# Another order of work in the x rounds of an eight-core attention and FFN kernel

## What was changed

The up-projection, split into an outer part (banks 7 and 4) and an inner part (banks 5 and 6), moves to the head of a round. The query turn and the key norm stand behind the first x piece, the turn of the round before behind the second, the key projection and the query norm (now of round r - 2, before of r - 3) behind the third. The first bound is made in the last round, ahead of its fourth piece. VectorE, ScalarE and GpSimd get orders to match: VectorE's `norm` and `turned` are cut into parts, and the query rotation stands between them; GpSimd sets the columns of ones in two parts. The first attention steps are interleaved anew with what is left of rounds 6 and 7. No arithmetic is added or removed.

```diff
@@ -341,6 +341,7 @@
+                def ones(name, lo, hi):
+                    p.memset(ap3(zt, lo * P, [[S, P], [P, hi - lo]]), 1.0).then_inc(pool1, 1)
+                    c.up("pool1", name)
+
+                p.wait_ge(pe1, c("pe1", "T", NCH - 2))
+                ones("z", 0, 28)
+                qsquare(6)
                 p.wait_ge(pe1, c("pe1", "T", NCH - 1))
-                p.memset(ap3(zt, 0, [[S, P], [P, 32]]), 1.0).then_inc(pool1, 1)
-                c.up("pool1", "z")
+                ones("z7", 28, 32)
+                ksquare(7)
 
                 w3 = ap3(wuvf, 0, [[1024, P], [P, 8], [1, P]])
...
-                qsquare(6)
-                ksquare(7)
                 qsquare(7)
 
                 for n in range(32):
@@ -564,6 +570,7 @@
                 def turn(r):
 
                     e.wait_ge(dve1, c("dve1", "z", r))
+                    e.wait_ge(dve1, c("dve1", "krope", r))
...
-                def uq(r):
-                    e.wait_ge(dve1, c("dve1", "kr", r))
+                def uq_outer(r):
+                    e.wait_ge(dve1, c("dve1", "cqT", r))
                     if r:
                         e.wait_ge(dve1, c("dve1", "kred", r - 1))
-                    if r >= 2:
-                        e.wait_ge(dve1, c("dve1", "qred", r - 2))
-                    e.matmul(bank(7), cqT[:], wuqb[:, 1536:2048], start=True, stop=True)
-                    e.matmul(bank(4), cqT[:], wuqb[:, 0:512], start=True, stop=True)
+                    e.matmul(bank(7), cqT[:], wuqb[:, 1536:2048], start=True, stop=True).then_inc(pe1, 1)
+                    c.up("pe1", "uqr", r)
+                    if r:
+                        e.wait_ge(dve1, c("dve1", "qred", r - 1))
+                    else:
+                        e.wait_ge(dve1, c("dve1", "kr", 0))
+                        e.wait_ge(dve1, c("dve1", "zT", 0))
+                    e.matmul(bank(4), cqT[:], wuqb[:, 0:512], start=True, stop=True).then_inc(pe1, 1)
+                    c.up("pe1", "uq", r, 0)
+
+                def uq_inner(r):
+                    e.wait_ge(dve1, c("dve1", "cqT", r))
                     e.wait_ge(act1, c("act1", "kn", r))
                     for k in (1, 2):
-                        i = e.matmul(bank(4 + k), cqT[:], wuqb[:, k * 512:(k + 1) * 512], start=True, stop=True)
-                    i.then_inc(pe1, 1)
-                    c.up("pe1", "uq", r)
+                        e.matmul(bank(4 + k), cqT[:], wuqb[:, k * 512:(k + 1) * 512],
+                                 start=True, stop=True).then_inc(pe1, 1)
+                        c.up("pe1", "uq", r, k)
 
...
                 def qnorm(r):
                     e.wait_ge(*((act1, c("act1", "qsq", r)) if r < 6 else (pool1, c("pool1", "qsq", r))))
-                    if r < 6:
-                        e.wait_ge(dve1, c("dve1", "kr", r + 2))
-                    elif r == 6:
-                        e.wait_ge(act1, c("act1", "uq", 7, 0))
+                    if r < 7:
+                        e.wait_ge(dve1, c("dve1", "zT", r + 1))
+                        e.wait_ge(dve1, c("dve1", "kr", r + 1))
                     else:
...
                 def bound(b):
                     lo, hi = BOUNDS[b]
                     e.wait_ge(dve1, c("dve1", "bound", b))
-                    if b:
+                    if b == 0:
+                        e.wait_ge(dve1, c("dve1", "cqT", 6))
+                    else:
...
-                for r in range(NCH):
+                for r in range(6):
+                    if r >= 2:
+                        uq_inner(r - 2)
+                        uq_outer(r - 2)
                     main(r, 0)
-                    if r >= 2:
-                        uq(r - 2)
-                    main(r, 1)
-                    main(r, 2)
-                    if r >= 1:
-                        turn(r - 1)
-                    main(r, 3)
                     if r >= 2:
                         qturn(r - 2)
                         knorm(r - 2)
-                    if r >= 3:
-                        qnorm(r - 3)
+                    main(r, 1)
+                    if r >= 1:
+                        turn(r - 1)
+                    main(r, 2)
                     if r >= 1:
                         knope(r - 1)
+                    if r >= 2:
+                        qnorm(r - 2)
+                    main(r, 3)
+                uq_inner(4)
+                uq_outer(4)
+                main(6, 0)
+                knorm(4)
+                qturn(4)
+                main(6, 1)
+                turn(5)
+                main(6, 2)
+                knope(5)
+                qnorm(4)
+                main(6, 3)
+                uq_outer(5)
+                uq_inner(5)
+                main(7, 0)
+                qturn(5)
+                knorm(5)
+                main(7, 1)
+                turn(6)
+                main(7, 2)
+                knope(6)
+                bound(0)
+                qnorm(5)
+                main(7, 3)
+                uq_outer(6)
+                uq_inner(6)
...
                     elif p_.first:
                         e.wait_ge(pool1, c("pool1", "z"))
+                        e.wait_ge(dve1, c("dve1", "z", 7))
+                        e.wait_ge(dve1, c("dve1", "krope", 7))
+                    if p_.first and p_.n == 28:
+                        e.wait_ge(pool1, c("pool1", "z7"))
...
-                uq(6)
-                bound(0)
                 scores(0)
+                qturn(6)
+                knorm(6)
                 turn(7)
                 values(0)
-                qturn(6)
                 scores(1)
-                knorm(6)
                 scores(2)
                 knope(7)
-                qnorm(5)
                 values(1)
-                uq(7)
                 scores(3)
+                qnorm(6)
+                scores(4)
                 values(2)
-                scores(4)
+                uq_outer(7)
+                uq_inner(7)
+                scores(5)
+                scores(6)
+                values(3)
                 qturn(7)
-                values(3)
-                scores(5)
                 values(4)
+                values(5)
+                scores(7)
+                scores(8)
                 knorm(7)
-                scores(6)
-                values(5)
-                qnorm(6)
-                scores(7)
+                scores(9)
                 values(6)
-                scores(8)
                 values(7)
-                scores(9)
                 NP_ = len(PAIRS)
...
+                def scaled(r):
+                    if r:
+                        v.wait_ge(pe1, c("pe1", "T", r - 1))
                     v.wait_ge(act1, c("act1", "rstd", r))
-                    for k, o_ in enumerate(spots):
+                    for k, o_ in enumerate(spots(r)):
                         dst = zt[:, (4 * r + k) * P:(4 * r + k + 1) * P] if k < 4 else cqb[:]
                         done1(v.tensor_scalar(dst, ps[:, o_:o_ + P], mvA[:, 2 * k:2 * k + 1], mvA[:, 2 * k + 1:2 * k + 2],
                                               op0=ALU.subtract, op1=ALU.mult), *(("z", r) if k == 4 else ()))
 
-                def turned(r):
+                def zturned(r):
                     v.wait_ge(pe1, c("pe1", "T", r))
                     if r:
                         v.wait_ge(pe1, c("pe1", "kn", r - 1))
                     done1(v.tensor_copy(zT[:], bankb(4)[:, 0:512]), "zT", r)
...
+                def cqturned(r):
+                    v.wait_ge(pe1, c("pe1", "T", r))
                     if r:
-                        v.wait_ge(pe1, c("pe1", "uq", r - 1))
+                        v.wait_ge(pe1, c("pe1", "uqr", r - 1))
+                        for k in range(3):
+                            v.wait_ge(pe1, c("pe1", "uq", r - 1, k))
                     o_ = 2 * ((r % 2) * 1024 + 896)
                     done1(v.tensor_copy(cqT[:], psb[:, o_:o_ + P]), "cqT", r)
+
+                def krturned(r):
...
-                for r in range(1, NCH):
-                    norm(r - 1)
+                for r in range(1, 6):
+                    if r >= 2:
+                        cqturned(r - 2)
+                    if r >= 3:
+                        qred(r - 3)
+                    stats(r - 1)
+                    spreads(r - 1)
                     if r == 1:
                         wuq_scaled()
                     if r >= 2:
                         qrope(r - 2)
-                    turned(r - 1)
+                    scaled(r - 1)
                     if r >= 2:
                         qcopy(r - 2)
+                    krope(r - 1)
+                    if r >= 2:
                         kred(r - 2)
-                    if r >= 3:
-                        qred(r - 3)
+                    zturned(r - 1)
+                    krturned(r - 1)
+                cqturned(4)
+                qred(3)
+                stats(5)
+                spreads(5)
+                qrope(4)
+                scaled(5)
+                krope(5)
```

(129 more changed lines are left out.)

## What the kernel has to compute

```python
cq = layernorm(x @ w_dq) * gamma_q                 # x: (2, 4096, 2048), cq: 128 wide
q = cq @ w_uq                                      # 16 heads, 96 plain + 32 rotary
q_states = concat(q[:, :96], rope(q[:, 96:]))
ckv_kr = x @ w_dkv                                 # 128 + 64 wide
ckv = layernorm(ckv_kr[:, :128]) * gamma_kv
k_rope = rope(ckv_kr[:, 128:])
k_nope, v = split(ckv @ w_ukv)                     # 4 kv heads, 64 + 256
attn = softmax(causal(q_states @ concat(k_nope, k_rope).T / sqrt(128)))
x = layernorm(x + (attn @ v) @ w_o)
h = square(relu(bitlinear(x, w_up)))               # 8-bit activations, ternary weights
out = layernorm(x + bitlinear(h, w_down))
```

## Where the time went without the edit

| what | value |
|---|---|
| time, median of 2 runs | 1026.07 us (1025.95 to 1026.2) |
| profiled execution's own time | 1027.4 us |
| span of its slowest core | 1025.7 us |
| TensorE busy | 952.9 us (93%) |
| VectorE, ScalarE, GpSimd busy | 617.3, 485.8, 282.9 us |
| chain that ended last | PE 78%, DMA 9%, DVE 5%, issue 3% |

### One profiled run, no edit

How to read it: one execution, slowest core, us unless ns; L and a number is a source line. 1 busy time by engine, 2 the same in 40 slices (tenths; PEclk the granted TensorE clock), 3 DMA queues, 4 the chain that set the end, 5 groups by cost and what they waited for, 6 DMA issues and landing times.

```text
span 1025.7 us, 16432 instructions; the slowest of 8 cores (1020.1 to 1025.7 us)
## 1 busy us (share of the span) xinstructions
PE 952.9 (93%) x5376; PEld 479.0 (47%) x5376; DVE 617.3 (60%) x933; ACT 485.8 (47%) x482; POOL 282.9 (28%) x172
## 2 busy tenths in 40 slices
PE   1678868999999999999999999999999999999997
PEld 1566634444444444444444444444444444444444
DVE  1378864346766755327887855555557997543444
ACT  1056676789899999972432233433312660000001
POOL 1777644022121221100110222222224224322200
PEclk9999989899999999999999999999999999999999
DMA  9999932238999978429688267777747733644044
GB/s 285 339 337 329 338 118 84 82 120 283 329 321 333 332 261 280 165 91 334 222 296 330 89 250 257 268 273 264 275 171 246 246 136 129 228 164 161 4 165 165
DMA packets 33631, 233.33 MB, mean 227 GB/s; under 512 B 3728, under 2 KB 4880, under 8 KB 5648
## 3 DMA queue, kind: packets, MB, share of 16 engines
q1 hardware_dynamic: 30672, 220.75, 62.4%
q10 hardware_dynamic: 2736, 10.49, 2.9%
q0 software_dynamic: 144, 1.05, 0.3%
HBM read 219.69 MB, written 12.58 MB: 226 GB/s over the span
## 4 chain that ended last, share of the span: by engine, by line
PE 78%; DMA 9%; DVE 5%; issue 3%; ACT 2%; POOL 2%; SPq 0%; DVEq 0%; ACTq 0%; POOLq 0%
PE ps L858 22%; PE ps L945 15%; PE ps L703 11%; PE ps L683 10%; DMA ring<-x_pc 8%; PE ps L804 6%; PE ps L915 5%; PE ps L717 3%; DMA ring<-w_pc 1%; ACT e L1506 1%; POOL xT L469 1%; PE ps L558 1%; PE ps L964 1%; PE ps L686 1%; PE ps L742 1%
## 5 line engine op out<-in xcount | busy, mean ns | idle before, releaser
L1506 ACT ACTIVATE e<-ps,negB 128x1536 bf16<-128x1536 f32 (+3 forms) x197 | 268.8, 1402 | 29.1 <-PE ps L686 16.3
L523 POOL TENSOR_SCALAR wq<-ring 128x2048 bf16<-128x2048 int32 x64 | 127.8, 2008 | 409.0 <-DVE ring L1223 202.4
L858 PE MATMUL ps<-xqA,wq 128*128 128x512 bf16 x1024 | 222.0, 379 | 0.1
L945 PE MATMUL ps<-wq,hT 128*128 128x512 bf16 x736 | 159.0, 379 | 0.0
L683 PE MATMUL ps<-q,kf 128*128 128x512 bf16 (+2 forms) x576 | 153.1, 364 | 5.9 <-ACT e L1506 4.5
L858 PEld LDWEIGHTS ps<-xqA,wq 128*128 128x128 bf16 x1024 | 100.1, 98 | 120.3 <-issue 0.6
L703 PE MATMUL ps<-e,zt 128*128 128x512 bf16 (+2 forms) x576 | 147.9, 365 | 6.7 <-ACT e L1506 2.5
L512 POOL CAST wob<-ring 128x2048 bf16<-128x2048 f32 x32 | 59.7, 1894 | 195.4 <-PE ps L717 184.1
L945 PEld LDWEIGHTS ps<-wq,hT 128*128 128x128 bf16 x736 | 72.0, 98 | 86.8
L804 PE MATMUL ps<-wp,q 128*128 128x512 bf16 x512 | 112.3, 379 | 0.0
L1570 ACT ACTIVATE rl<-ps 128x512 f32<-128x512 f32 x64 | 38.2, 597 | 148.2 <-PE ps L858 133.2
(11 more groups left out here) (162 smaller groups left out, 1042.5 us busy)
## 6 DMA issues: line engine op xcount, KB each, us to landing
ring<-w_pc SPq DMA_DIRECT2D x128, 1024.0 KB, 8.0
ring<-x_pc SPq DMA_DIRECT2D x32, 1024.0 KB, 14.3
ring<-wo_pc SPq DMA_DIRECT2D x32, 1024.0 KB, 8.6
out_own<-y SPq DMA_DIRECT2D x7, 1024.0 KB, 3.9
y<-x_own SPq DMA_DIRECT2D x5, 1024.0 KB, 9.2
y<-x_dram ACTq DMA_DIRECT2D x4, 1024.0 KB, 9.5
x_dram<-yt ACTq DMA_DIRECT2D x3, 1024.0 KB, 10.6
yt<-x_own SPq DMA_DIRECT2D x2, 1024.0 KB, 23.4
```

Of the source, the lines that this page charges most:

```text
L523: p.tensor_scalar(wq[n % 8][:], ringi[SLOT[("wf", n)]][:], 1.0, -1.0, op0=ALU.min, op1=ALU.max).then_inc(pool4_, 1)
L858: i = e.matmul(bank(bnk), wq[n % 8][:, k % 4 * 512 + b * P:k % 4 * 512 + (b + 1) * P], ap3(xqA, half * 4 * D + k * P, [[OWN * D, P], [D, 4 ...
L945: i = e.matmul(bank(DOWN_BANK[oc][q]), hT[:, kb * 1024 + q * P:kb * 1024 + (q + 1) * P], wq[n % 8][:, k % 4 * 512:(k % 4 + 1) * 512], star ...
L1506: a.activation(E[k % 3][:, 0:p_.width], ps[:, at0:at0 + p_.width], AF.Exp, scale=CSC, bias=negB[:, p_.n:p_.n + 1]).then_inc(act2, 1)
```

## On the chip

The kernel now needs 0.63% more time.

The kernel after takes 1033.93 us (median; before 1026.44 us on the same chip), a ratio of 1.0063 with a 95% interval of 1.005 to 1.0076: slower by 0.6%, where 0.8% faster was forecast. The two medians take in all executions, the ratio leaves out one before and three after in which one die ran longer at a lower clock (without them the medians are 1026.35 and 1032.65 us). The profiled execution took 1035.04 us on a span of 1033.3 us; the slowest core is core 6, and the median core went from 1021.7 to 1028.5 us.

What follows compares the result with a forecast made beforehand. The load of x was taken to bound the kernel to about 126 us, TensorE and its helpers from 128 us. Gains of 4 + 5 = 9 us, against 1 us of slip, gave 1018 us, range 1012 to 1024.

Steps and rivals of the forecast that it cites:

- TensorE sits 2.06 us of 12 idle there: Rounds loading x, 100 to 112 us: work put into this idle time costs nothing unless it holds up an x piece.
- 1 us by which the last x product slips: End of the x rounds: the fuller last rounds were to delay the last x product by 1 us, set against the gain.
- 4 us of work moved out: Stretch behind x: some 4 us of TensorE work was to leave it, with first scores estimated at 130 us.
- 5 us of idle time: TensorE from 130 us on: half of 10.3 us idle was expected to go, 5 us.
- possible gain: Clock of 0.83 and 0.82 from 130 to 150 us: shorter idle time might return up to 3 us, none counted.
- The rival: x rounds: the turn stalls TensorE 2 to 3 us each round awaiting VectorE, about 1031 us; no separate chance given.
- the x stream runs dry of free buffers: Load of x: the stalls in every round were to leave it without free buffers, ending at about 1031 us.

## Looking back

### Why the prediction was wrong

**The main cause.** The new order put the query turn (the transposes of the rotated queries) behind the first x piece of a round and the turn of the keys behind the second. Both depend on a chain on VectorE that begins with the last product of the round before: statistics, rotation of the queries (done 5.2 us after that product), scaling, rotation of the keys (done 9.7 us after it, where before it was 7.0 us). TensorE runs its matmuls in their order and had one up-projection and one x piece to do meanwhile, 2.4 us in the round read. So it waited 2.5 to 4.2 us ahead of the query turn in each of rounds 3 to 5 (longest wait 3.1 to 4.2 us by core, before 1.7 us), and 16 of these 24 query turns then took 1.86 or 1.87 us in place of 1.06 us, at the lower clock. x therefore ended at 141.4 us and not at 127.8 us, and this took back more than the 8.3 us gained behind x. The load was not the reason: the last x piece landed at 123.5 us, before at 123.3 us, and TensorE never waited for one from 60 us on.

Three runs show it. With VectorE's chain alone shortened by about 2 us a round (the rotation of the queries left out in rounds 0 to 4, every order as it was) x ended at 133.5 us, and the kernel took 1027.2 us on the chip where the kernel after took 1034.3 us. With the rotation moved further back in the chain instead, x ended at 159.1 us and the one run took 1051.2 us. With 28 matmuls of zeros in each wait, which kept the clock at 1.00 and left the wait, x ended at 137.0 us. So about 4.4 us of the 13.6 us are the clock's, and the other 9.2 us are the work moved ahead of the end of x (4.2 us) and the longer waits (about 5 us, the rest).

**The step that failed: "TensorE sits 2.06 us of 12 idle there, so work that is put into these rounds costs nothing as long as it doesn't hold up an x piece."** The rounds meant are those in which x is loaded. The step took idle time as room and did not ask whether the new steps would hold up a piece. TensorE was idle there because each round already had a dependent wait (1.7 us ahead of the inner up-projection) and short waits for x (2.0 to 3.4 us a core from 60 us on). The new waits didn't fill such gaps, they made x pieces wait behind them, until x no longer set the pace. From the turn of round 1 to the end of x, idle time went from 11.8 to 16.2 us and busy time from 56.9 to 66.6 us (medians of the cores). Of the 9.7 us busy, 4.2 us are the work moved ahead (query turn 0.89, key norm 0.86, two query norms 1.75, key projection 0.43, bound 0.25); the rest is for the most part the same work at a lower clock. Nor did a DMA share of 1.00 prove that x sets the pace: from 100 to 112 us it was 0.99 at the same 339 GB/s in the kernel after, while TensorE waited for VectorE. The pieces lay in their buffers: the last product of x ended 17.9 us after its piece had landed, before 4.5 us.

**The term that was mis-sized: 1 us by which the last x product slips.** It measured 13.6 us. (On the core read before, that product ended at 128.1 us; 127.95 us is the start of the query turn beside it.) The gain behind x was forecast as 4 us of work moved out and 5 us of idle time, 9 us, and measured 8.3 us; its parts came out as 5.5 us less busy time (24.0 to 18.6 us) and 3.1 us less idle time (10.7 to 7.7 us), so that the sum was nearer than its terms. The first scores came 0.7 us behind the end of x, before 7.9 us.

**The clock was named only as a possible gain.** Its mean from 60 to 125 us was 1.00 in all cores before and 0.82 to 0.95 after. With the matmuls of zeros in the wait the kernel took 1028.1 us, where the kernel after took 1033.9 and 1034.3 us on two other chips. How much of this is the clock's is not settled to a microsecond: x ended 4.4 us earlier, and by the spans of the cores at a mean clock over 0.975, each less that of the kernel before on the same chip, the gain is only 1.6 us (4.4 to 2.8 us). The Trainium skill, page "TensorE: Matmul & The Clock Gate", section "What's actually happening", says that an idle array falls to half its clock and that activity releases it. The trace agrees: transposes 1.06 us in the rounds before, 1.87 us behind a wait of 3.6 us.

**The rival had most of the mechanism.** Named as the strongest way to be slower was a stall of 2 to 3 us in every round because VectorE wasn't ready, with 1031 us. The stall came, ahead of the query turn rather than the turn of the keys, and 1033.9 us was measured. Its last link, that the x stream runs dry of free buffers, did not come: the last piece landed as early as before. The stall was left out of the sum, although VectorE's chain could have been laid against TensorE's new order from the timeline of before.

**What didn't explain it.** Moving the query turn and the turn of the keys one x piece later each gave 1032.7 us and left the end of x at 141.5 us, as the waits went to the steps behind them. Rotating the queries first gave 1042.5 us, as the wait went from the query turn (1.36 us) to the turn (3.98 us). It is the length of VectorE's chain against all that TensorE has ahead of its next uses, not one place.

**Left open.** From the attention loop on, the median core is about 1.4 us longer after than before (6.8 us by span, 5.4 us at the loop's start); no run took that apart. On the two chips of the later runs pairs of cores of the kernel before were at a mean clock of 0.96, and it took 1042 to 1044 us there, more than the kernel after; why was not tried. So the 0.6% loss is that of the first chip, and what holds on the others is the later end of x and the longer span of the cores that kept their clock (4.4 us). How the chain and the clock share the gain of the shortened chain was not parted either, as its clock rose too (0.96 to 1.00).

### What to carry to other kernels

Idle time of an in-order engine is room only if the new step's inputs are ready when its turn comes: write down, from the timeline of before, when the last producer ends and what the engine has to do until then, for each step in its new place. A reordering that shortens a tail by a few microseconds (8.3 us here) can lose more than that (13.6 us) if it adds one wait to each round of a loop that runs in front of it. In this kernel waits of some 3 us on TensorE cost twice, once as such and once in the clock behind them: the end of x came 9.2 us late with the clock held up (4.2 us of it the moved work) and 13.6 us late without.

### What the runs showed of the hardware

A VectorE operation on 5 values a partition (L1073, from SBUF to SBUF) took 0.17 us in some rounds and up to 1.90 us in others. Kernel after, core 4, VectorE's row and the GpSimd cast beside it:

```profile
L1073 DVE TENSOR_SCALAR mvA<-mvA x1: 1824/1824/1824, 96.9 to 96.9; 128x5 f32<-128x5 f32 x1
```
```profile
96.84 1.89 POOL L470 CAST xT<-ring 128x2048 bf16<-128x2048 f32 x1
```

It started 0.1 us behind the cast and ended with it (96.93 + 1.82 = 98.75 us against 98.73 us); in the next round the same holds (113.83 + 0.69 against 112.61 + 1.89 us). Over all cores 30 of the 56 instructions of L1073 up to 145 us took over 0.3 us, and each of the 30 ended within 0.06 us of the end of a cast. The instruction lies in the chain that bounds the rounds. The Trainium skill, page "SBUF — State Buffer", section "SBUF: two separate sides", says that GpSimd and a VectorE instruction in a mode that uses two ports (or with two inputs from SBUF) share a port pair, which the one that starts first holds to its end while the other blocks; the trace agrees, as the long ones all ended with a cast.
